# Low halves of the expert weights: every subtract on GpSimd, the last fourteen inside the expert stage

### Which function is being tuned?

```python
x = x + tanh(g_xattn) * gated_long_conv(ctx, ctx, layernorm(x), ssm_kernel, D)
t = layernorm(x).reshape(-1, 256)
route = sigmoid(t @ router_w); e_of = argmax(route, 1); p = max(route, 1)
for e in range(8):                       # gate_w, up_w: (8, 256, 512); down_w: (8, 512, 256)
    h = silu(t @ gate_w[e]) * (t @ up_w[e])
    out += where(e_of == e, h @ down_w[e], 0)
x = x + tanh(g_ffn) * out * p
```

### What was edited?

GpSimd makes all 24 low halves, counted by one semaphore. Pieces 10 to 23 are made two at a time between the gather for block s + 4 and the send of block s, for s = 0 to 6. VectorE's subtracts are gone. ScalarE (which reuses the storage of old pieces) and TensorE wait on the one count.

```diff
@@ gpsimd
+            def split_low(q):
+                pool.wait_ge(high_made, q + 1)
+                nc.gpsimd.tensor_tensor(part(q, 1), whole(q), part(q, 0), ALU.subtract).then_inc(low_made, 1)
             for q in range(POOL_LOWS):
-                pool.wait_ge(high_made, q + 1)
-                nc.gpsimd.tensor_tensor(part(q, 1), whole(q), part(q, 0), ALU.subtract).then_inc(pool_low, 1)
+                split_low(q)
...
             for s in range(NBLK):
                 if_there(gather, s + 4)
+                for q in range(POOL_LOWS + 2 * s, min(POOL_LOWS + 2 * s + 2, PIECES)):
+                    split_low(q)
                 if_there(send, s)
@@ scalar, high(q)
-                elif q < AHEAD + POOL_LOWS:
-                    act.wait_ge(pool_low, q - AHEAD + 1)
                 else:
-                    act.wait_ge(dve_low, q - AHEAD - POOL_LOWS + 1)
+                    act.wait_ge(low_made, q - AHEAD + 1)
@@ vector
-            def split_low(q):
-                dve.wait_ge(high_made, q + 1)
-                nc.vector.tensor_tensor(part(q, 1), whole(q), part(q, 0), ALU.subtract).then_inc(dve_low, 1)
...
                 normalise(s + 1, 1 - par, (s + par) * 8 + 16)
-                if split:
-                    split_low(s * 2 + EARLY)
                 gated(s, par)
                 low_xT(s + 1, 1 - par)
-                if split:
-                    split_low(s * 2 + EARLY + 1)
...
-            for q in range(POOL_LOWS, EARLY):
-                split_low(q)
             normalise(0, 0, 16)
             low_xT(0, 0)
             normalise(1, 1, 16)
-            split_low(EARLY)
             gated(0, 0)
             low_xT(1, 1)
-            split_low(EARLY + 1)
@@ tensor, gate_up
-                if isinstance(s, int) and s < 3:
-                    pe.wait_ge(pool_low, 3 * s + 3)
-                else:
-                    pe.wait_ge(pool_low, POOL_LOWS)
-                    pe.wait_ge(dve_low, (min(s * 3 + 3, PIECES) if isinstance(s, int) else PIECES) - POOL_LOWS)
+                pe.wait_ge(low_made, min(s * 3 + 3, PIECES) if isinstance(s, int) else PIECES)
```

More of the change, by code:

```diff
@@ L176, in flamingo_gated_block @@
         wr_in = sem("wr_in"); wts_in = [sem(f"wts_in{i}") for i in range(4)]
-        wts_scaled = sem("wts_scaled"); high_made = sem("high_made"); pool_low = sem("pool_low")
-        dve_low = sem("dve_low")
+        wts_scaled = sem("wts_scaled"); high_made = sem("high_made"); low_made = sem("low_made")
         xT_low = sem("xT_low"); hT_low = sem("hT_low")
```

### What did one profiled run look like?

How to read it: one execution, slowest core, us unless ns; L and a number is a source line. 1 busy time by engine, 2 the same in 40 slices (tenths; PEclk the granted TensorE clock), 3 DMA queues, 4 the chain that set the end, 5 groups by cost and what they waited for, 6 DMA issues and landing times.

```text
span 152.4 us, 2311 instructions
## 1 busy us (share of the span) xinstructions
PE 126.8 (83%) x582; PEld 75.1 (49%) x583; DVE 108.3 (71%) x203; ACT 82.4 (54%) x114; POOL 83.1 (55%) x84
## 2 busy tenths in 40 slices
PE   0489981999999999989729928999999999998830
PEld 0473541455454444379323414567766577655520
DVE  0036579489999999978689935999999854545320
ACT  0477695949598200934799633866578323332300
POOL 6007799079998997799550563025665352222040
PEclk9999997589999999999555999999999999999998
DMA  3979999999995000000008033002201121100000
GB/s 103 337 186 322 391 410 412 409 407 413 409 410 215 2 0 0 0 2 4 0 0 278 0 83 76 15 0 71 58 15 64 41 69 42 38 34 21 16 34 4
DMA packets 10315, 20.55 MB, mean 135 GB/s; under 512 B 1469, under 2 KB 6624, under 8 KB 10304
## 3 DMA queue, kind: packets, MB, share of 16 engines
q1 hardware_dynamic: 8752, 17.86, 31.6%
q0 software_dynamic: 1056, 2.51, 5.8%
q10 hardware_dynamic: 496, 0.03, 0.2%
HBM read 18.26 MB, written 2.53 MB: 136 GB/s over the span
## 4 chain that ended last, share of the span: by engine, by line
DVE 32%; issue 23%; PE 20%; POOL 9%; DMA 5%; ACT 5%; DVEq 1%; POOLq 0%; SPq 0%; ACTq 0%
PE banks L917 7%; POOL out_dram L376 6%; DVE att L610 6%; DVE ring L601 6%; DVE ring L598 5%; POOL xcs L367 3%; DVE qT L545 3%; DMA xcs<-in_ctx_dram 3%; DMA xcs<-rows_dram,fetch 3%; PE banks L805 2%; PE banks L827 2%; DVE stats L551 2%; PE banks L852 2%; PE banks L828 1%; PE banks L829 1%
## 5 line engine op out<-in xcount | busy, mean ns | idle before, releaser
L917 PE MATMUL banks<-store_w,ring 128*128 x264 | 46.8, 327 | 2.8 <-DVE ring L724 1.1
L348 POOL TENSOR_TENSOR ring<-kT 128x440 f32 (+1 forms) x32 | 34.4, 1106 | 15.7 <-DVE kT L545 8.9
L917 PEld LDWEIGHTS banks<-store_w,ring 128*128 128x128 f16 x264 | 24.9, 98 | 19.3 <-issue 4.7
L454 ACT ACTIVATE store_w<-store_w 128x1024 f16<-128x1024 f32 x24 | 24.4, 1048 | 14.7 <-PE banks L829 14.7
L376 POOL DMA_INDIRECT out_dram<-ring,store x11 | 11.1, 1006 | 33.8 <-DVE ring L746 33.8
L459 ACT ACTIVATE store_w<-store_w x24 | 23.1, 1042 | 1.8 <-DMA store_w<-in_L_ffn_down_w_dram 1.8
L361 POOL TENSOR_TENSOR store_w<-store_w 128x1024 f16<-128x1024 f32 x10 | 21.1, 2135 | 4.2 <-ACT store_w L454 4.2
L367 POOL DMA_INDIRECT xcs<-rows_dram,fetch x11 | 13.9, 1264 | 11.2 <-DVE store L707 6.3
L827 PE MATMUL banks<-ring,store_w 128*128 128x416 f32 x32 | 16.1, 586 | 3.9 <-DVE ring L601 3.9
L610 DVE TENSOR_REDUCE att<-ring 128x1024 f32 (+1 forms) x16 | 19.2, 1203 | 0.0
L720 DVE TENSOR_TENSOR store_w<-store_w 128x1024 f16<-128x1024 f32 x14 | 17.0, 1217 | 0.0
(11 more groups left out here) (118 smaller groups left out, 146.5 us busy)
## 6 DMA issues: line engine op xcount, KB each, us to landing
store_w<-in_L_ffn_gate_w_dram SPq DMA_DIRECT2D x8, 512.0 KB, 13.9
store_w<-in_L_ffn_up_w_dram SPq DMA_DIRECT2D x8, 512.0 KB, 14.6
store_w<-in_L_ffn_down_w_dram SPq DMA_DIRECT2D x8, 512.0 KB, 15.1
store_w<-kpad_dram SPq DMA_DIRECT2D x4, 512.0 KB, 5.8
rows_dram<-ring SPq DMA_DIRECT2D x1, 1036.0 KB, 5.2
xcs<-in_ctx_dram SPq DMA_DIRECT2D x2, 512.0 KB, 4.8
xcs<-in_x_dram SPq DMA_DIRECT2D x2, 512.0 KB, 8.2
xcs<-rows_dram,fetch POOLq DMA_INDIRECT x11, 3.5
```

The costliest lines, as they stand in the source:

```text
L348: nc.gpsimd.tensor_tensor(kv[:, u, a].rearrange("p (r n) -> p r n", r=APART), strided(k, 0, [(B, APART), (1, SB)]), strided(k, LEFT * B, [ ...
L454: nc.scalar.activation(part(q, 0), whole(q), ACT.Copy).then_inc(high_made, 1)
L917: mm = nc.tensor.matmul(out, x_parts[:, x_low, k * P:k * P + P], w.rearrange("p o n -> p (o n)"), start=first, stop=(k == chunks - 1 and x ...
```

### How long did it take before?

| | before |
|---|---|
| time, median of 3 | 153.57 us (152.48 to 154.55) |
| profiled execution: its time, its span | 154.16 us, 152.4 us |
| busy: TensorE, VectorE, ScalarE, GpSimd | 126.8, 108.3, 82.4, 83.1 us |
| low halves on VectorE | 14 subtracts, 1217 ns each |
| from 104 to 110 us: TensorE, VectorE, GpSimd busy | 5.94, 5.88, 3.12 us of 6.00 |
| from 122 to 128 us: TensorE, VectorE, GpSimd busy | 6.00, 3.20, 2.96 us of 6.00 |
| sends of GpSimd waiting for VectorE's sums | 33.8 us in 11 waits |

### Did it help?

Change in run time: +21.8%.

| | before | changed |
|---|---|---|
| time, median | 153.10 us (152.48 to 154.55, 4 runs) | 186.47 us (185.80 to 188.04, 4 runs) |
| ratio, 95% interval | | 1.218 (1.206 to 1.230) |
| profiled execution: its time, its span | 154.16, 152.4 us | 186.13, 184.4 us |
| first gate_up to the start of the ninth (blocks 0 to 8) | 37.8 us | 71.7 us |
| from there to the end | 23.2 us | 23.6 us |

The change costs 33.4 us, all of it between the first gate_up and that of block 8.

What follows compares the result with a forecast made beforehand. The prediction took GpSimd's in-order chain, with TensorE waiting for its pieces, as the bound: block 7 near 146.7 us, 28 us after it, about 176 us, plus 4 us for the clock: 180 us, range 171 to 187.

Steps and rivals of the forecast that it cites:

- TensorE sets the pace of the stage: Expert stage: gate_up groups of blocks 6 and 7 start 4.84 us apart without idling; VectorE's fourteen 1.22 us subtracts hardly on path.
- GpSimd's round is 7.3 us: GpSimd's in-order chain: gather, two subtracts of 2.135 us, send and 0.3 us of gaps, against TensorE's 4.84 us.
- A ring closes from block 5 on: GpSimd and TensorE: the send ahead of a pair waits for a down product whose block's gate_up waited for the pair before.
- Block 6 starts near 135, block 7 near 146.7 us: TensorE's late gate_up starts: block 7 at 146.7 us instead of 124.45, 22 us late.
- The granted clock falls during the waits, some 4 us: Waits of some 7 us ahead of blocks 5, 6 and 7 halve the clock; partly hidden, 4 us in all.
- The rule behind it: Slices with TensorE busy 1 or 2 tenths drop the granted clock to 5 tenths, lasting through a busy slice after.
- What follows block 7 stays, 28 us: From block 7's start to the kernel's end: 28 us, unchanged, giving about 176 us before the clock.

### Why was the prediction right, and where its sum was not?

The forecast was slower, 180 us in a range of 171 to 187; measured were 186.5 against 153.1 us. The direction and the main cause held, but that the median lies 0.5 us inside the range is in part luck: an earlier start of the stage that was not forecast (2.2 us, last point below) hid part of a mis-sized term. **The fourteen subtracts on GpSimd stand in that engine's order between the gather of one block and the send of another, and the whole expert stage is tied into that order**: the first eight steps of TensorE took 71.7 us instead of 37.8. Leaving parts out one after the other divides the 33.9 us: with subtracts of 64 columns in place of 1024 (the products then leave the low halves out) the eight steps took 55.4 us, so 16.3 us go with the length of the subtracts; with ScalarE's high halves moved behind its copy of the rows as well, 46.3 us, so 9.0 us go with the tie through ScalarE (2.0 of them because the product group of block 6 then ran at full clock, 2.76 us instead of 4.80); with gate_up freed from the wait for low halves too, 40.0 us, so 6.3 us go with the place of the last pairs behind a send (8.2 us by the steps of blocks 5 to 8, 1.7 of them the clock of block 7's group; that kernel's own first group ran at the low clock, 1.7 us). The 2.2 us above the 37.8 are in large part that same group. The shares hold for this order of leaving out: with the subtracts at full length, moving the high halves alone gave less than 1 us.

Point by point:

- *TensorE sets the pace of the stage, so VectorE's subtracts were hardly on the path.* Right. With GpSimd's subtracts shortened to 0.29 us each, the first two steps took 4.50 and 4.61 us, against 4.49 and 4.62 before; with the tie through ScalarE and the wait for low halves gone too, the later steps took 4.6 to 5.1 us, no less than the 4.6 to 4.9 before.
- *GpSimd's round is 7.3 us: gather, two subtracts, send and gaps.* **This term was mis-sized: the rounds took 9.07 us.** The parts themselves sum to 6.5 us with 0.97 us gathers. The other 2.55 us the sum left out: they come from a consumer of the common count, ScalarE, whose high halves reuse the storage of earlier pieces. It waited 22.3 us for GpSimd in 9 waits, and behind a pair came a high half, the copy of the rows, their low half and VectorE's sum, before the send could go. With that tie and the meeting described next taken away, the sends went 6.98 us apart and the kernel took 178.4 us.
- *A ring closes from block 5 on, in which a send waits for the down product of a block whose gate_up waited for the pair before.* From block 6 to block 7 it did: GpSimd waited 5.13 us for the sum of block 5, and the step took 13.7 us. But another ring, through ScalarE, had closed three blocks earlier: the steps from block 2 to block 5 already took 9.1 us each. With the high halves moved alone, the time hardly fell (185.7 us), because a second cost stepped in: VectorE's normalisation ran beside GpSimd's pair and took 4.57 us in every other round. The Trainium skill, "SBUF — State Buffer", section "Who interferes with whom", says that a VectorE operation of this kind (tensor_scalar) can take a port pair that it shares with GpSimd, and that whichever engine comes first holds the pair for a whole instruction while the other is blocked. The trace agrees that the normalisation was blocked, with 4.57 us against 0.40, but it lasted across two subtracts, and its record begins 0.20 us before theirs.
- *Block 6 starts near 135, block 7 near 146.7 us.* They started at 140.6 and 154.3. The 5.6 us of block 6 are the same term again: each pair inherits the rounds before. From block 6 to block 7 the forecast had 11.7 us and the trace 13.7, and the 2.0 us more are the slow group of block 6, which the forecast counted under the clock.
- *The granted clock falls during the waits, some 4 us.* The two gate_up groups behind the waits of 6.1 and 7.0 us took 4.71 and 4.67 us at a mean granted clock of 0.58, against 2.76 at full clock, 3.9 us in all. The total fits, its make-up does not: the forecast put three blocks at about 4 us each, partly hidden; it was two at 1.9 to 2.0, as the down products behind these groups ran at full clock again (1.47 us). The rule behind it was read too widely from the page before: of three inner slices with TensorE at 1 or 2 tenths, the one from 87.6 us kept its clock at 9 tenths. Two earlier groups were slow too (5.30 and 4.92 us), inside rounds that GpSimd's order set. Filling the waits with products brought the two groups to 2.76 us, but the kernel took 188.7 us, no less than without, so what the clock costs in total was not shown by a run.
- *What follows block 7 stays, 28 us.* It took 30.1 us, 1.9 of them the slow group just named.
- Not forecast: the stage began 2.2 us earlier than before (first gate_up at 89.2 instead of 91.4 us). Of this, 0.87 us is the first gather, which took 1.14 us instead of 2.01 without two VectorE subtracts beside it. Had the stage begun as before, the time would have been about 188.7 us (an estimate: 186.5 and 2.2), outside the range.

### What carries over to other kernels?

Before work moves to another engine that runs in order, write down that engine's whole round and every engine that waits on the moved result, those that only wait to reuse its storage included; the round is the sum along the longest loop through them, not the sum of the engine's own work. A work item placed between two transfers costs by its place as well as its length: here more than half of the loss stayed when the length of each subtract fell from 2.13 to 0.29 us. And when a wait is taken away, look at what now runs at the same time.

### What did the runs show of the hardware?

- The same subtract (128 x 1024, float32 to float16) takes 2134 ns on GpSimd and 1217 ns on VectorE, 1.75 times. The Trainium skill, "GPSIMD Engine Reference", section "3. Performance versus the Vector engine", gives 1.96 times for a float32 add of 2048 elements. The trace agrees that GpSimd is the slower one, by less here.
- VectorE and GpSimd hold each other up in both directions. A VectorE normalisation of 0.40 us took 4.57 us beside two GpSimd subtracts, which kept their 2.1 us. The other way round, GpSimd's gathers took longer beside VectorE's subtracts. The timeline of both engines in the kernel before:

```profile
107.25 1.21 DVE L720 TENSOR_TENSOR store_w<-store_w 128x1024 f16<-128x1024 f32 x1
107.52 1.79 POOL L367 DMA_INDIRECT xcs<-rows_dram,fetch  x1 [0.31 <-issue]
```

  A gather takes 0.97 us where nothing runs beside it; here the subtract has 0.94 us to go when the gather begins, and the gather is 0.82 us longer. Three more gathers of the stage began with 0.57 to 0.61 us of a subtract to go and were 0.44 to 0.48 us longer. Without VectorE's subtracts the mean gather fell from 1264 to 980 ns. Within the stage TensorE did not wait for these gathers; ahead of the stage, the first gather was 0.87 us shorter without them.
- In the profiled executions of three of the changed kernels TensorE stood 2.1 to 3.3 us before the last block with no releaser in the trace, and not in the other four. What it waits for there stays open.
